# Retention attention: a ScalarE copy and a GpSimd add in place of VectorE's residual add, statistics four tiles behind

### Which function is being tuned?

```python
def _L1_attn_ref(x, wq, wk, wv, wo, gn_w, gn_b):          # H = 16 heads of d = 16, T = 64
    q, k, v = (heads of x @ wq.T, x @ wk.T, x @ wv.T)
    D = jnp.where(causal, gammas[:, None, None] ** safe_dist, 0.0)
    scores = jnp.einsum('bhid,bhjd->bhij', q, k) * D
    y = jnp.einsum('bhij,bhjd->bhid', scores, v).transpose(0, 2, 1, 3)
    mean, var = y.mean(axis=(1, 3), keepdims=True), y.var(axis=(1, 3), keepdims=True)
    y = (y - mean) * jax.lax.rsqrt(var + GN_EPS)
    y = y.reshape(B, T, C) * gn_w + gn_b
    return y @ wo.T

x = x + _L1_attn_ref(_layernorm(x, axis=-1), ...)
```

### What was edited?

ScalarE copies the projected rows from `psY` into one of two new SBUF buffers `YB`, for tile i-3 in round i, between the squares and the result step. GpSimd adds that buffer to x, for tile i-5 after it has spread the queries of tile i. TensorE's `output` waits for the copy's semaphore `s_yc` in place of `s_x`. VectorE loses `update` and takes the statistics of tile i-4 in place of i-2.

```diff
+        YB = [sb("rn_out", [P, DIM]) for _ in range(2)]
+        s_yc = sem("out_copied")
 # gpsimd
+                def add(i):
+                    pool.wait_ge(s_yc, i + 1)
+                    nc.gpsimd.tensor_tensor(X[:, i, :], X[:, i, :], YB[i % 2][:, :], ALU.add).then_inc(s_x, 1)
                 for i in range(TILES):
                     ...
                     last.then_inc(s_q, 1)
+                    if i >= 5:
+                        add(i - 5)
+                for i in range(TILES - 5, TILES):
+                    add(i)
 # tensor
                 def output(i):
                     pe.wait_ge(s_at, i + 1)
                     if i:
-                        pe.wait_ge(s_x, i)
+                        pe.wait_ge(s_yc, i)
 # scalar
+                def out(i):
+                    act.wait_ge(s_y, i + 1)
+                    if i >= 2:
+                        act.wait_ge(s_x, i - 1)
+                    nc.scalar.copy(YB[i % 2][:, :], psY[:, 0:DIM]).then_inc(s_yc, 1)
+
                 for i in range(TILES):
                     if i:
                         roots(i - 1)
                     squares(i)
+                    if i >= 3:
+                        out(i - 3)
                     if i:
                         result(i - 1)
                 roots(TILES - 1)
+                out(TILES - 3)
                 result(TILES - 1)
+                out(TILES - 2)
+                out(TILES - 1)
 # vector
-                def update(i):
-                    dve.wait_ge(s_y, i + 1)
-                    nc.vector.tensor_tensor(X[:, i, :], psY[:, 0:DIM], X[:, i, :], ALU.add).then_inc(s_x, 1)
                     ...
-                    if i >= 2:
-                        update(i - 2)
                     square_sums(i)
-                    if i >= 2:
-                        statistics(i - 2)
+                    if i >= 4:
+                        statistics(i - 4)
                 variance(TILES - 1)
                 scales(TILES - 1)
-                update(TILES - 2)
-                update(TILES - 1)
-                statistics(TILES - 2)
-                statistics(TILES - 1)
+                for i in range(TILES - 4, TILES):
+                    statistics(i)
```

### What does the profiler show before the change?

One profiled execution on the slowest core, in us unless ns is written; L12 is line 12 of the kernel. 1 busy time (PEld: TensorE's weight loads), 2 busy tenths in 40 slices (PEclk: granted clock), 3 DMA queues, 4 the chain that ended last, 5 costly groups with the idle time before them and its releaser, 6 DMA issues. The chain is left out here.

```text
span 2774.0 us, 84786 instructions
## 1 busy us (share of the span) xinstructions
PE 2512.8 (91%) x36489; PEld 2132.3 (77%) x36489; DVE 1701.0 (61%) x3422; ACT 1389.6 (50%) x3486; POOL 732.0 (26%) x1090
## 2 busy tenths in 40 slices
PE   7999888999968999999999867996998878999988
PEld 6888656777757899999997667995777756999577
DVE  6877675666657333333324664657887877777663
ACT  3888424555432444444442323435886544777342
POOL 3232102212102300000000303433445735666300
PEclk9999999999988999999999978997999999999999
DMA  3110003212021100000000032325220003111000
GB/s 98 37 37 21 1 0 99 63 33 63 3 63 61 48 17 17 17 17 17 2 2 25 3 131 92 126 81 183 89 89 1 3 2 100 54 50 48 1 1 31
DMA packets 118228, 126.76 MB, mean 46 GB/s; under 512 B 10877, under 2 KB 110152, under 8 KB 117864
## 3 DMA queue, kind: packets, MB, share of 16 engines
q1 hardware_dynamic: 114024, 110.93, 12.9%
q0 software_dynamic: 3840, 10.49, 1.2%
HBM read 105.67 MB, written 15.73 MB: 44 GB/s over the span
## 5 line engine op out<-in xcount | busy, mean ns | idle before, releaser
L1157 ACT ACTIVATE s_ca_probs<-s_ca_scores,s_ca_neg_max 128x256 f32<-128x256 f32 x768 | 352.7, 477 | 35.3 <-DVE s_ca_neg_max L1203 26.3
L1203 DVE TENSOR_REDUCE s_ca_neg_max<-s_ca_scores 128x4 f32<-128x1024 f32 x192 | 233.7, 1219 | 46.5 <-PE s_ca_scores L1056 25.3
L2212 DVE COPY s_mx_w_mixed<-s_mx_ps 128x512 f32<-128x512 f32 x256 | 163.6, 684 | 96.6 <-PE s_mx_ps L2058 83.1
L1073 PE MATMUL s_ca_probs_flipped<-identity,s_ca_probs 128*128 128x128 f32 x1536 | 210.6, 280 | 1.7 <-ACT s_ca_probs L1157 1.7
L1073 PEld LDWEIGHTS s_ca_probs_flipped<-identity,s_ca_probs 128*128 128x128 f32 x1536 | 164.4, 141 | 40.1 <-issue 20.8
L2167 ACT COPY s_mx_w_mixed<-s_mx_ps 128x512 f32<-128x512 f32 x256 | 137.3, 589 | 108.7 <-PE s_mx_ps L2045 86.1
L1157 ACT ACTIVATION_READ_ACCUMULATOR s_ca_probs<-s_ca_scores,s_ca_neg_max 128x1 f32 x768 | 160.3, 209 | 0.0
L1164 ACT COPY s_ca_probsT<-s_ca_probs_flipped 128x512 f32<-128x512 f32 x192 | 115.2, 600 | 77.7 <-PE s_ca_probs_flipped L1073 77.7
L300 POOL TENSOR_SCALAR x_normed_transposed<-x_normed_transposed,h_cc_rstd,h_cc_shift 128x256 f32<-128x256 f32 x56 | 30.6, 555 | 446.7 <-PE s_cc_out L1450 271.3
L971 POOL TENSOR_TENSOR s_ca_inv_spread<-s_ca_inv_sums,h_ca_own_half 128x128 f32<-128x128 f32 x192 | 72.6, 399 | 287.2 <-DVE s_ca_inv_sums L1225 287.2
L82 PE MATMUL s_cc_shared<-s_cc_ctxT_low,h_cc_wkv_high 128*128 128x256 f32 x512 | 146.0, 285 | 2.2 <-DVE s_cc_ctxT_low L1556 2.2
(11 more groups left out here) (571 smaller groups left out, 7554.4 us busy)
## 6 DMA issues: line engine op xcount, KB each, us to landing
h_ca_ctxT<-in_ctxT SPq DMA_DIRECT2D x96, 256.0 KB, 3.4
h_mx_w_by_input<-in_L_ffn_eW1T SPq DMA_DIRECT2D x16, 512.0 KB, 5.4
h_mx_w_by_hidden<-in_L_ffn_eW2T SPq DMA_DIRECT2D x8, 1024.0 KB
h_re_win<-in_L_ffn_W_in SPq DMA_DIRECT2D x8, 1024.0 KB, 5.9
h_ca_ctx<-in_ctx SPq DMA_DIRECT2D x32, 256.0 KB, 2.8
x_normed_transposed<-in_ctx SPq DMA_DIRECT2D x7, 1024.0 KB, 5.4
h_re_wout<-in_L_ffn_W_out SPq DMA_DIRECT2D x8, 512.0 KB, 3.8
choice_results<-s_rt_zeros SPq DMA_DIRECT2D x4, 1024.0 KB, 10.6
```

What stands on the lines that cost most here:

```text
L1073: last = nc.tensor.transpose(psT[u % len(psT)][:, 2 * a + c, :], PR[b % 2][:, 4 * n + 2 * h + a, c * P:(c + 1) * P], ident[:, :])
L1157: last = nc.scalar.activation(PR[b % 2][:, p, :], psS[:, p // 2, (p % 2) * NKEY:(p % 2 + 1) * NKEY], ACT.Exp, bias=nmax[b % 2][:, p:p + 1] ...
L1203: nc.vector.tensor_reduce(nmax[b % 2][:, 4 * n:4 * n + 4], psS[:, 2 * n:2 * n + 2, :].rearrange("p r (g k) -> p r g k", g=GR), AX_X, ALU.m ...
L2212: last = nc.vector.tensor_copy(part(int(name[1]), r), bank(j, r))
```

### How fast was the old version?

| what | value |
|---|---|
| median of 3 runs | 2775.71 us (2772.74 to 2777.46) |
| the profiled execution: time, span | 2775.8 us, 2774.0 us |
| granted TensorE clock, mean over the span | 0.966 |
| busy over the span: PE, DVE, ACT, POOL | 91%, 61%, 50%, 26% |
| 16 center steps of VectorE (L3217), first to last start | 1549.8 to 1607.4 us |
| stretch 1553 to 1604 us (51.0 us): busy PE, DVE, ACT, POOL | 40.61, 43.88, 24.33, 14.20 us, clock 1.00 |

### Did it help?

Run time went up by 1.4%.

The changed kernel takes 2818.2 us (median of 4 runs, 2812.66 to 2819.2) against 2776.59 us (2772.74 to 2778.24) before: ratio 1.0142, 95% interval 1.0129 to 1.0154. It is slower, by about 42 us. The ratio isn't exactly the quotient of the two medians, which would be 1.0150.

A forecast was written before the change was run, and what follows sets the result against it. The prediction took a ring through two engines, 3.87 us a round, as the bound; 12 x 1.84 = 22 us plus 1 to 3 us in the tail, about 25 us, gave 2802 us, range 2793 to 2822.

The forecast's parts named there:

- the wait behind it: TensorE's output of tile i-2 needs ScalarE's copy i-3, issued behind squares, center and means of round i; 1.84 us a round.
- the fall of the clock: TensorE's clock dropping inside the loop after idle stretches, adding 10 to 20 us; chance one in three.
- the sum: Total added time: 12 x 1.84 = 22 us in rounds 3 to 14, 1 to 3 us more at the end, about 25 us.
- a ring of center, attend, variances, scores and decay: The 3.87 us round runs through two engines in this loop, and VectorE isn't full, idling 0.45 us before the decay.
- its wait for the scores: VectorE's 0.45 us idle before decay, mostly lengthened by removing the 0.42 us update; at most a few hundredths a round gained.
- attend stands behind it in order: On TensorE, attend i+1 can't start before the delayed output ends, at 2.41 us after center's start instead of 0.57.
- The ring grows by 1.84 us: Rounds 3 to 14 lengthen from 3.87 to about 5.7 us each, 22 us over twelve.
- The tail: Stage's end, where copies and outputs alternate and a GpSimd add follows; 1 to 3 us more.
- busy about 60% of a round: TensorE's expected busy share in the lengthened round, given beside the possible clock drop.

### Why was the prediction right, and which term was too small?

The forecast was slower, 2802 us in a range of 2793 to 2822, against 2776; measured were 2818.2 us. The direction and the wait behind it were right; the fall of the clock was kept out of the sum, and two smaller things were off.

The main cause is a new wait that closes on itself. The output projection of a tile reuses a PSUM buffer, and the change reads that buffer one round later than before: ScalarE's copy of tile i-3 comes behind its squares of tile i, which need VectorE's centered rows of tile i, which need the means that TensorE computes just ahead of the waiting output. TensorE then idled 2.40 us in each of twelve rounds and its clock fell to 1.2 GHz behind the idle stretch. A round went from 3.865 to 6.85 us, and twelve rounds make 35.7 of the 41.7 us by which the profiled execution grew: about 20 us are the wait and 16 us the clock. With the copy moved one round earlier and nothing else, the kernel took 2777.9 us, ratio 1.0003 (0.9993 to 1.0012); with the kernel before and only VectorE's update moved one round later, it took 2819.28 us, ratio 1.0148.

- *The round is a ring of center, attend, variances, scores and decay, and taking 0.42 us off VectorE gives at most a few hundredths and mostly lengthens its wait for the scores.* The size was right: with the copy one round earlier the round was 3.82 us against 3.865. The place was not: the wait for the scores stayed at 0.44 us, and what opened was a wait of 0.20 us for ScalarE's squares, which the update had filled before.
- *The output must wait for the copy, and attend stands behind it in order.* Right; the trace names the copy as what ended TensorE's idle 2.40 us. The Trainium skill, "PSUM — Partial Sum Buffer", section "Engine vs sequencer instructions", states that TensorE's matmuls start and complete in program order and that ScalarE's queue is a strict FIFO. The trace agrees: attend, whose inputs had been ready since center's end 2.83 us earlier (1581.62 us), started at 1584.45 us, right behind the output, and the copy came right behind the squares, though its own input had been in PSUM since the round before.
- *The ring grows by 1.84 us at full clock, 22 us over twelve rounds.* Nearly: with five throwaway products in a part of TensorE's wait, five of the twelve rounds kept 2.4 GHz, and these took 5.54 us with the wait for the copy still in them, so the growth is 1.68 us, or 20 us over twelve. The copy is 0.35 us, not 0.42, and successive instructions overlap a little.
- *The tail gives 1 to 3 us.* Right: from center 15 to the last statistics 9.86 us against 7.22, 2.6 us more.
- *If the clock falls inside the loop, 10 to 20 us more, one chance in three.* This is the term that failed. Its price was right: 1.31 us a round and about 16 us over twelve. But the forecast of 2802 us took the full clock for the likeliest case and so counted it as nothing, while the clock fell in every one of the twelve rounds, to 0.75 on average. That 2818.2 us lie just 16 us above 2802 is partly chance: the wait and the tail came to 23 us and not 25, and 1.8 us in the first rounds and 1.6 us outside the stage, which were in no term, made up for it. The fall should not have been priced as a separate risk, since it came with the forecast wait: TensorE went from 6.28 busy in 7.73 us (two rounds) at a clock of 1.00 to 4.46 in 6.86 us at 0.75, and the kernel with VectorE's update moved one round later had nearly the same wait, 2.31 us, and the same clock, 0.75.
- A further 1.8 us were not in the sum: in the changed kernel the clock had fallen already in the rounds ahead of the waiting ones, after the same 1.69 us of idle time that the kernel before came through at full clock.
- The sum itself is a microsecond off: 22 us and a tail of 1 to 3 give 2799 to 2801 us from the 2775.71 measured before, not 2802. And TensorE "busy about 60% of a round" is 55% by the 6.28 us of two rounds and the forecast 5.7 us. Neither changes the direction.

Not settled: the part behind the stage took 4.9 us more in the profiled execution, and 3.3 us had been saved ahead of it, where both kernels run the same program. Most of it isn't tied to the wait. From 105 us behind the stage to the end, the changed kernel and the three kernels of the experiments all took 3.7 to 4.0 us more than the one before, the one without the wait too. In the first 105 us the differences were +1.2 us for the changed kernel, +1.2 with the update late, -0.2 with the throwaway products in the wait and -3.0 with the copy one round earlier. No experiment looked into either.

### What carries over to other kernels?

When work moves to another engine, follow the release of the buffer and not only the load of the engines: write down in which round of the new engine's loop the reader comes, what stands ahead of it there, and whether that needs something the waiting engine does just before its wait. An index off by one in a software pipeline cost 42 us, while the moved work itself cost nothing in the loop and 1.5 us in the tail, and the relief of an engine that was waiting anyway gave 0.04 us a round. And price a new TensorE wait in a short loop at the lower clock as well as the higher: here the clock cost about another 1.31 us a round beside the wait's 1.68.

### What did the runs show of the hardware?

The granted clock can fall and rise again in every round of a 6.85 us loop: at 0.50 through output and attend, at 1.00 through scores, means and nearly all of the idle stretch. Only work directly behind the idle stretch pays, the output 2.04 us instead of 1.11 and attend 1.19 instead of 0.85; the scores kept their 0.69 us. The start of the stage didn't always come out the same for the same instructions: after 1.69 us without work, attend took 0.85 us in the kernel before and 1.17 us in the changed one, whose stage began 3.3 us earlier. In the other kernels it took 1.05 us where the stage began 1.7 us earlier than before, 1.17 where 0.8 earlier, and 0.85 where 0.9 later; what decides is open. The two rows stand in the timelines of the kernel before and of the changed kernel, in this order:

```profile
1554.92 0.85 PE L3117 MATMUL s_rn_pso<-s_rn_weightsT,l1a_v 64*32 64x64 f32 x64 [1.69 <-DVE s_rn_centered L3217]
```

```profile
1551.63 1.17 PE L3127 MATMUL s_rn_pso<-s_rn_weightsT,l1a_v 64*32 64x64 f32 x64 [1.69 <-DVE s_rn_centered L3238]
```

ScalarE's copy of 128x256 float32 from PSUM to SBUF took 0.35 us, shorter than its square of the same shape in SBUF at 0.42. GpSimd's add of 128x256 float32 took 0.72 us by its rows; the steps of VectorE beside it, such as the statistics that ran in the same stretch (0.42 us), didn't lengthen.
